# Issuing the scatters of sorted records inside later stages of a GNN kernel

### Which function is being tuned?

```python
x = x + _L0_gnn_ref(_layernorm(x, axis=-1), ..., node_type_4, edge_type_8, src, dst)   # typed edges
x = x + _L0_ffn_ref(_layernorm(x, axis=-1)[None], ...)[0]                              # experts
x = x + _L1_gnn_ref(_layernorm(x, axis=-1), L1_gnn_W, edge_index)                      # graph convolution
x = x + _L1_ffn_ref(_layernorm(x, axis=-1)[None], ...)[0]
x = x + _L2_gnn_ref(_layernorm(x, axis=-1), edge_index, edge_weight, 3125, ...)
x = x + _L2_ffn_ref(_layernorm(x, axis=-1)[None], ..., L2_ffn_edge_index)[0]           # routed over the other graph
x = x + _L3_gnn_ref(_layernorm(x, axis=-1), edge_index, ...)                           # attention, the first edges again
x = x + _L3_ffn_ref(_layernorm(x, axis=-1)[None], ...)[0]
```

### Which lines change?

A class `Scatter` holds the records and their places in SBUF beyond the end of `sort_edges`, and issues a given number of columns when asked. `sort_edges` ends once records and places are in SBUF. For the edges, 32 columns are issued by GpSimd in the layernorm, 76 in each of the three projections, and the 156 left over, seven after each tile's copies, in the relation-row stage, whose GpSimd stream is unrolled over the 25 tiles. The routes are sorted just before the graph convolution, and all 256 columns are issued in its second stage. Each stage waits at its end for the columns issued in it.

```diff
-def layernorm_T(nc, R, name, src, gamma=None, beta=None, norm=True, to=None):
+def layernorm_T(nc, R, name, src, gamma=None, beta=None, norm=True, to=None, side=None, columns=0):
...
+        if side is not None:
+            landed = st.sem("records_landed")
         with st.block() as block:
+            if side is not None:
+                @block.gpsimd
+                def _(pool):
+                    first = side.next
+                    pool.wait_ge(landed, 16 * (side.columns(columns, landed) - first))
...
-def gcn(nc, R, name, table):
+def gcn(nc, R, name, table, side):
...
+            @block.gpsimd
+            def _(pool):
+                pool.wait_ge(landed, 16 * side.columns(side.EC, landed))
...
+class Scatter:
...
+    def __enter__(self):
+        self.ctx = ExitStack()
+        self.recs = self.ctx.enter_context(self.nc.sbuf_tensor(self.name + "_records", [P, self.EC, REC], I32))
+        self.pos = self.ctx.enter_context(self.nc.sbuf_tensor(self.name + "_positions", [P, self.EC], I32))
+        return self
...
+    def columns(self, n, landed):
+
+        for c in range(self.next, min(self.next + n, self.EC)):
+            self.nc.gpsimd.indirect_dma_start(
+                out=self.rec[:, :], in_=self.recs[:, c, :], in_offset=None,
+                out_offset=bass.IndirectOffsetOnAxis(ap=self.pos[:, c:c + 1], axis=0)).then_inc(landed, 16)
+        self.next = min(self.next + n, self.EC)
+        return self.next
...
-def sort_edges(nc, R, name, src, dst, kind, E, rec, tile_of):
+def sort_edges(nc, R, name, src, dst, kind, E, rec, tile_of, out):
...
-                pool.wait_ge(recs_ready, 1)
-                pool.wait_ge(pos_ready, 1)
-                pool.wait_ge(emptied, 16)
-                for c in range(EC):
-                    nc.gpsimd.indirect_dma_start(
-                        out=rec[:, :], in_=recs[:, c, :], in_offset=None,
-                        out_offset=bass.IndirectOffsetOnAxis(ap=pos_i[:, c:c + 1], axis=0)
-                    ).then_inc(scattered, 16)
-                pool.wait_ge(scattered, EC * 16)
...
-def l1_gnn(nc, R, A, edges):
+def l1_gnn(nc, R, A, edges, ends, rec, tile_of):
     layernorm_T(nc, R, "l1g_ln", R.x)
     project(nc, R, "l1g_h", D, load_plain(A["L1_gnn_W"]), [(R.xn, 0, D)])
-    gcn(nc, R, "l1g", edges)
+    with Scatter(nc, "sr", ends.shape[1], rec) as side:
+        sort_edges(nc, R, "sr", ends[0], ends[1], None, ends.shape[1], rec, tile_of, side)
+        gcn(nc, R, "l1g", edges, side)
...
-def typed_project(nc, R, name, W, oh, dst, add, clear=None):
+def typed_project(nc, R, name, W, oh, dst, add, clear=None, side=None, columns=0):
...
+            if side is not None:
+                @block.gpsimd
+                def _(pool):
+                    first = side.next
+                    pool.wait_ge(landed, 16 * (side.columns(columns, landed) - first))
...
-def relation_rows(nc, R, name, att, msg, pri, vt, table):
+def relation_rows(nc, R, name, att, msg, pri, vt, table, side, columns):
...
-                def tile(it, k, b):
+                first = side.next
+                for it in range(T):
                     pool.wait_ge(made_v, 2 * it + 2)
-                    nc.gpsimd.tensor_copy(xs[:, b, 0], R.xt[:, :, ds(it * P, P)])
-                    nc.gpsimd.tensor_copy(xs[:, b, 1], vt[:, :, ds(it * P, P)]).then_inc(staged, 1)
-                each_tile(pool, tile)
+                    nc.gpsimd.tensor_copy(xs[:, it % 2, 0], R.xt[:, :, it * P:(it + 1) * P])
+                    nc.gpsimd.tensor_copy(xs[:, it % 2, 1], vt[:, :, it * P:(it + 1) * P]).then_inc(staged, 1)
+                    last = side.columns(columns, landed)
+                pool.wait_ge(landed, 16 * (last - first))
...
+        with Scatter(nc, "se", E, S.rec) as side:
+            sort_edges(nc, R, "se", A["src"], A["dst"], A["edge_type_8"], E, S.rec, S.tile_of, side)
+            node_types(nc, R, "l0g_nt", A["node_type_4"], A["L0_gnn_skip"], S)
+            layernorm_T(nc, R, "l0g_ln", R.x, side=side, columns=32)
...
+                    typed_project(nc, R, "l0g_kp", A["L0_gnn_k_linears"], S.oh, kn, False, side=side, columns=76)
+                    typed_project(nc, R, "l0g_vp", A["L0_gnn_v_linears"], S.oh, vn, False, side=side, columns=76)
+                    typed_project(nc, R, "l0g_qp", A["L0_gnn_q_linears"], S.oh, R.xn, False, side=side, columns=76)
...
+                relation_rows(nc, R, "l0g_r", A["L0_gnn_relation_att"], A["L0_gnn_relation_msg"],
+                              A["L0_gnn_relation_pri"], v_t, S.table, side, -(-(side.EC - side.next) // T))
...
-        sort_edges(nc, R, "se", A["src"], A["dst"], A["edge_type_8"], E, by_dst, tile_of)
-        sort_edges(nc, R, "sr", ends[0], ends[1], None, M, route_dst, route_tile)
         l0_gnn(nc, R, A, edges, (by_dst, tile_of, most_blocks(E)))
         l0_ffn(nc, R, A, edges)
-        l1_gnn(nc, R, A, edges)
+        l1_gnn(nc, R, A, edges, ends, route_dst, route_tile)
```

More of the change, by code:

```diff
@@ L888, in record_rows, with columns_of, __init__, __exit__ @@
     return most_blocks(E) * SLOT + (P - E // EC) * EC
-def sort_edges(nc, R, name, src, dst, kind, E, rec, tile_of):
+def columns_of(E):
     EC = -(-E // P)
-    EC += -EC % SLABS
+    return EC + -EC % SLABS
+class Scatter:
+    def __init__(self, nc, name, E, rec):
+        self.nc, self.name, self.rec, self.EC, self.next = nc, name, rec, columns_of(E), 0
+    def __enter__(self):
[3 more added lines that the diff above has]
+        return self
+    def __exit__(self, *exc):
+        self.ctx.close()
+        return False
+    def columns(self, n, landed):
[6 more added lines that the diff above has]
+def sort_edges(nc, R, name, src, dst, kind, E, rec, tile_of, out):
+    EC = columns_of(E)
     CW = EC // SLABS
@@ L912, in sort_edges @@
         oh = st.sb("one_hot", [P, T, EC], BF16)
-        recs = st.sb("records", [P, EC, REC], I32)
+        recs = out.recs
         empty = st.sb("empty", [P, SC * CHUNKS, REC], I32)
@@ L933, in sort_edges @@
         pos = st.sb("position", [P, EC])
-        pos_i = st.sb("position_i", [P, EC], I32)
+        pos_i = out.pos
         pa = st.ps("sums", [P, 512])
@@ L956, in sort_edges @@
         pos_ready = st.sem("positions_ready")
-        scattered = st.sem("records_scattered")
         chain_s = st.sem("dve_chain")
@@ L2985, in l0_gnn @@
         S.ohg = ctx.enter_context(nc.sbuf_tensor("l0g_types_gated", [P, T, NT], F32))
[L2986 to L2997, removed]
+        E = A["src"].shape[0]
+        with Scatter(nc, "se", E, S.rec) as side:
+            sort_edges(nc, R, "se", A["src"], A["dst"], A["edge_type_8"], E, S.rec, S.tile_of, side)
+            node_types(nc, R, "l0g_nt", A["node_type_4"], A["L0_gnn_skip"], S)
+            layernorm_T(nc, R, "l0g_ln", R.x, side=side, columns=32)
+            with nc.sbuf_tensor("l0g_k", [P, T, D], F32) as kn:
+                with nc.sbuf_tensor("l0g_v", [P, T, D], F32) as vn:
+                    typed_project(nc, R, "l0g_kp", A["L0_gnn_k_linears"], S.oh, kn, False, side=side, columns=76)
+                    typed_project(nc, R, "l0g_vp", A["L0_gnn_v_linears"], S.oh, vn, False, side=side, columns=76)
+                    typed_project(nc, R, "l0g_qp", A["L0_gnn_q_linears"], S.oh, R.xn, False, side=side, columns=76)
+                    layernorm_T(nc, R, "l0g_kT", kn, norm=False)
+                    v_t = kn[:].rearrange("p t d -> p (t d)").rearrange("p (c n) -> p c n", c=NC)
+                    layernorm_T(nc, R, "l0g_vT", vn, norm=False, to=v_t)
+                relation_rows(nc, R, "l0g_r", A["L0_gnn_relation_att"], A["L0_gnn_relation_msg"],
+                              A["L0_gnn_relation_pri"], v_t, S.table, side, -(-(side.EC - side.next) // T))
         with ExitStack() as inner:
```

### What did one profiled run look like?

One profiled execution on the slowest core, in us unless ns is written; L12 is line 12 of the kernel. 1 busy time (PEld: TensorE's weight loads), 2 busy tenths in 40 slices (PEclk: granted clock), 3 DMA queues, 4 the chain that ended last, 5 costly groups with the idle time before them and its releaser, 6 DMA issues. The chain is left out here.

```text
span 11646.9 us, 161397 instructions
## 1 busy us (share of the span) xinstructions
PE 8482.8 (73%) x40291; PEld 6038.1 (52%) x40292; DVE 5596.0 (48%) x13842; ACT 3922.2 (34%) x12016; POOL 3768.8 (32%) x3838
## 2 busy tenths in 40 slices
PE   2010977777756651967899797979988997997799
PEld 1000434444435541744699565855655555664698
DVE  2021446666657775022211465147766665777211
ACT  0000135555411110211111354345545554554233
POOL 4756013333226661000000352035535554553000
PEclk9999987777777775977788555977767666776799
DMA  0000053333331114300112012023323333332000
GB/s 26 5 12 4 11 207 107 99 97 97 119 98 0 0 0 153 111 23 2 35 51 53 13 12 21 0 57 79 79 58 90 79 78 69 83 83 52 29 0 11
DMA packets 468487, 640.84 MB, mean 55 GB/s; under 512 B 250403, under 2 KB 369574, under 8 KB 455080
## 3 DMA queue, kind: packets, MB, share of 16 engines
q0 software_dynamic: 207360, 355.64, 14.2%
q1 hardware_dynamic: 260776, 281.81, 7.3%
HBM read 519.87 MB, written 117.31 MB: 55 GB/s over the span
## 5 line engine op out<-in xcount | busy, mean ns | idle before, releaser
L1401 POOL DMA_INDIRECT l3g_e_rows<-l3g_rows,l3g_e_records x1536 | 1494.9, 973 | 1225.4 <-PE l3g_e_sums L1472 784.7
L1472 PE MATMUL l3g_e_sums<-l3g_e_rows,l3g_e_one_hot 128*128 128x260 f32 x3072 | 1308.9, 601 | 21.1 <-DVE xn_all L1582 16.0
L1472 PEld LDWEIGHTS l3g_e_sums<-l3g_e_rows,l3g_e_one_hot 128*128 128x128 f32 x3072 | 879.9, 299 | 275.7 <-issue 64.0
L1542 DVE TENSOR_REDUCE l3g_e_block_max<-l3g_e_masked 128x2 f32<-128x1024 f32 x768 | 901.7, 1215 | 45.7 <-PE l3g_e_masked L1461 45.5
L1510 ACT ACTIVATE l3g_e_rows<-l3g_e_rows 128x64 f32<-128x64 f32 x3072 | 775.2, 335 | 12.5
L449 POOL DMA_INDIRECT edge_counts<-l0f_experts_total,l0f_experts_idx x416 | 643.5, 1547 | 399.2 <-issue 243.6
L2729 POOL DMA_INDIRECT l0g_edges_rows<-hgt_rows,l0g_edges_records x512 | 488.6, 954 | 863.8 <-PE l0g_edges_sums L2784 735.0
L1420 PEld LDWEIGHTS l3g_e_spread<-l3g_dst_max,l3g_e_one_hot_turned 128*128 128x128 f32 x3072 | 442.1, 222 | 317.9 <-issue 317.9
L1420 PE MATMUL l3g_e_spread<-l3g_dst_max,l3g_e_one_hot_turned 128*128 x3072 | 476.3, 282 | 120.7 <-DVEq L1566 94.5
L2865 ACT ACTIVATE l0g_edges_rows<-l0g_edges_rows 128x64 f32<-128x64 f32 x2048 | 500.6, 332 | 0.0
L1004 POOL DMA_INDIRECT edge_records<-se_records,se_position_i x416 | 399.2, 960 | 247.7 <-issue 134.4
(11 more groups left out here) (739 smaller groups left out, 18272.8 us busy)
## 6 DMA issues: line engine op xcount, KB each, us to landing
hgt_rows<-l0g_r_rows SPq DMA_DIRECT2D x25, 2064.0 KB
edge_counts<-l0g_ap_zeros SPq DMA_DIRECT2D x25, 1600.0 KB
l1g_deg_cnt<-edge_counts SPq DMA_DIRECT2D x25, 1600.0 KB
l1g_cnt<-edge_counts SPq DMA_DIRECT2D x25, 1600.0 KB
l2g_cnt<-edge_counts SPq DMA_DIRECT2D x25, 1600.0 KB
l3g_e_rows<-l3g_rows,l3g_e_records POOLq DMA_INDIRECT x1536
l3g_rows<-xn_all SPq DMA_DIRECT2D x15, 650.0 KB
l3g_e_records<-edge_records SPq DMA_DIRECT2D x384, 24.0 KB
```

Of the source, the lines that this page charges most:

```text
L1401: nc.gpsimd.indirect_dma_start(out=Gt[:, k, a, 0:ROW_W], out_offset=None, in_=S.table[:, :], in_offset=bass.IndirectOffsetOnAxis(ap=recs[: ...
L1472: ins = nc.tensor.matmul(po[:, 0:HF1], hot[:, k % ROWS4, a], Gt[:, k, a, 0:HF1], start=(a == 0), stop=(a == CHUNKS - 1))
L1542: nc.vector.tensor_reduce(tm[:, k % 2, 2 * half:2 * half + 2], pu[:, 2 * half:2 * half + 2, :], AX_X, ALU.max).then_inc(max_read, 1)
```

### What were the times without the change?

| what | before |
|---|---|
| time, median of 3 runs | 11666.11 us |
| profiled execution: time, span | 11648.65 us, 11646.9 us |
| TensorE busy; GpSimd busy | 8482.8 us (73%); 3768.8 us (32%) |
| scatter of edge records, 416 columns | 399.2 us busy, 960 ns each |
| scatter of route records, 256 columns | 247.9 us busy, 969 ns each |
| granted TensorE clock, 1190 to 1410 us; 1800 to 2400 us | 0.95 to 0.97; 0.76 |
| GpSimd's copies of operands in the relation-row stage | two of 0.40 us a tile |
| a scatter from issue to landing | 2.1 us median |

### Faster or slower?

Change in run time: -6.5%.

The changed kernel takes 10903.99 us, the median of 4 runs (10886.67 to 10924.18), against 11666.69 us before (4 runs on the same chip): a ratio of 0.9352, with a 95% interval of 0.933 to 0.9374, so 762.7 us less. The profiled execution spans 10902.9 us. That of before was one of its faster ones (11646.9 us), so the two traces differ by 744.0 us, and it is these 744 that stages can account for.

The account below looks back on a forecast made before the run. Stages follow one another, so both GpSimd-only scatter stretches lie on the path: 869 - 45 (relation rows) - 9 (projections) = 815 us less, 10851 us; stated as about 10855, between 10790 and 10950.

Parts of the forecast that it names:

- 869 and 54: Whole kernel: 869 us of scatter stretches leave the path; 45 us in relation rows and 9 in projections come back.
- Scatters that have time are free: Graph convolution: 256 columns, 330 us of scatters, stay hidden under matmuls of 373 us, as TensorE sets the pace.
- The layernorm "has more" time than its 41 us of scatters: Layernorm: its 32 columns take 41 us and the stage is longer, so nothing is added.
- Three microseconds for each projection: Three projections: 76 columns, 97 us, end about level with the matmuls at 97.7 us; 3 us added each.
- 45 us in the relation rows: Relation-row stage: GpSimd at 9.8 us a tile limits 22 tiles against TensorE's 6.9; about 45 us longer.
- head start: Relation-row stage: GpSimd starts during the weight load, partly softening the growth; no separate size given.
- Nothing for the stages between: Stages without moved scatters, such as the edge stage: the sum held no term for them.
- The way to the other side: Host stages: overlapped scatters stretch to over twice 1.28 us, growth equals what was removed, 11700 us; slower given 0.02.

### Why was the prediction right?

The main cause of the 763 us: two stretches in which GpSimd alone scattered records, 536 and 333 us at the head of the program, are gone from the path, since the same 672 scatters are now issued while other engines work, all but 32 of them in stages of matmuls. Moving the route scatters alone saved 254 us, moving the edge scatters alone 448. By the two traces 876 us left the path and 132 came back. The forecast had 869 and 54, and 10855 us; the measured 10904 lies in its range, 10790 to 10950. The mechanism was right, and what came back was put too low. That the range held is in part luck: the same change with a 2 us pause ahead of the edge stage took 10950.88 us.

**Scatters that have time are free.** The forecast counted nothing for the 256 scatters in the convolution, whose matmuls last longer. With the routes moved alone the convolution's matmuls ran 374.5 us, and in the whole change 373.6, against 373.2 before. This held.

**The layernorm "has more" time than its 41 us of scatters.** This failed, by 13.8 us. Two of the 32 scatters lasted 7.4 and 7.1 us, as VectorE was in a 6.8 us operation on two SBUF operands each time, and the stream ended some 10 us after the layernorm's own work, with its tail still to come. With no scatters in the layernorm it was back at 57.2 us, from node types to the first projection (57.4 before).

**Three microseconds for each projection.** The count was right, 76 columns end about when the projection's own work does; the price was 8.1 us each, 24.2 in all instead of 9. It is the scatters' tail: 8.6 us from the last scatter's end to the next stage's first load, where before 1.3 us passed after VectorE's last operation. With 60 columns instead of 76 the three took 288.9 us, as before the change (288.6). The trace of before held this tail already: the edge scatters ended at 687.1 us and the next stage began at 695.9.

**45 us in the relation rows, since GpSimd needs 9.8 us a tile against TensorE's 6.9.** Right in kind and near in size: a tile took 9.55 us, the matmuls 228.2 us instead of 172.7, and the stretch grew by 56.1. The forecast's 22 tiles at 2.9 us are 64; the 19 taken off for a head start had no working. GpSimd did run two tiles ahead, but then waited 9.0 us for TensorE. The two copies stand behind seven scatters in one stream. With the copies on ScalarE the matmuls took 196.8 us, still 24 more than before: the longest waits were then for the rows' stores to land.

**Nothing for the stages between.** This is the largest term that was missed whole: 34.2 us in the edge stage, which the change doesn't touch. TensorE's granted clock was lower there: the same 5156 matmuls got 0.72 of full speed instead of 0.76 and were busy 41 us longer. It is not a price of the scatters: with the routes alone moved, and the edge scatters left at their old place, the stage took 1471.9 us, with the edges alone moved 1400.8, and with a pause of 2 us ahead of it 1486.2 in the changed kernel and 1388.9 in the old one. That its length follows the granted clock is shown; why a program gets the clock it gets is not.

In the change's trace the clock stood at 0.50, the lower of its two levels, in the 158 us of the degree stage, which has no matmul (window, length, busy us by engine, granted clock, DMA share, GB/s):

```profile
3739.30:3897.70 158.40, 0.00 (x0) 0.00 (x0) 94.83 (x30) 0.23 (x1) 0.00 (x0) 0.50 0.70 259
```

The edge stage, with TensorE idle for 327 to 352 us in all, was granted a mean between the two levels, and its sums' matmuls of one shape lasted from 382 to 803 ns. The Trainium skill, "TensorE: Matmul & The Clock Gate", section "HAM oscillation — how this bites in real kernels", tells of a matmul kernel whose waits between groups of matmuls let the clock fall again and again. These rows agree with it, as far as a mean and the extremes can show it.

**The way to the other side.** It was feared that scatters stretch to more than twice their 1.28 us under busy engines. This did not come: in the projections one started every 1.27 us, in the convolution every 1.32.

### What carries over to other kernels?

A long run of small transfers that only GpSimd issues can go under a stage that outlasts it: here the convolution paid about 1 us for 256 columns, and the projections nothing for 60 each. Leave room for its tail, 5 to 9 us here, so that it is hidden too, and keep it off VectorE's long operations on two SBUF operands. Don't put it in front of work that another engine waits for in the same stream. And when two edits are compared that differ by less than a hundred microseconds, compare stage by stage: the moved parts alone saved 254 and 448 us, together 763, and the 61 us between are, in the traces, one untouched stage at different clocks (82.9 and 11.8 us longer with one part moved, 34.2 with both).

### What did the runs show of the hardware?

- An indirect scatter of 128 records of 48 bytes costs GpSimd 0.96 to 0.97 us and starts every 1.27 to 1.32 us, whether the other engines are idle or busy; beside a VectorE operation on two SBUF operands of 128x6400 it lasted until that had ended (7.39 and 7.06 us), beside a reduction of one operand of the same size it did not.
- A stage that ends on such scatters ended 5 to 9 us after the last of them (5.1 us in the layernorm, 8.6 in the first projection, 8.7 for the edge scatters before the change).
- One stage with the same 5156 matmuls was granted 0.66 to 0.76 of TensorE's full clock in eight kernels and took 1388.9 to 1486.2 us. With a 2 us pause ahead of it, it was 63 us longer in one kernel and no longer in another.
